# Gated-delta attention and ternary FFN on one core: v of chunk 4 ahead of chunk 1's output projection, chunk 4's gates and factors in the sixth FFN unit

## The diff under test

TensorE: v of chunk 4 is projected ahead of the output projection of chunk 1, chunk 6 is turned ahead of the broadcast of the first weight sums, and the broadcast of w3's sum comes one unit later. VectorE: the gates of chunks 0 and 1 are cut in two, with the reciprocal later; one weight sum moves from before chunk 0's masks to behind chunk 5's normalisation; the state and residual of chunk 0 move ahead of chunk 1's chain and masks; w3's last sum moves into the first FFN unit. Chunk 4's exponentials move from the end of the first group into the front, with a scratch of their own, and its gates and factors to the sixth unit (VectorE) and behind the rounding of w3 (GpSimd). ScalarE's weight sums stand in another order, with another scratch output for those of w3.

```diff
@@ -109,6 +109,7 @@
         abs_out = [w12T[:, DT * k:DT * k + DT, 2 * P:2 * P + SL // DT] for k in range(2)]
+        abs_out3 = [w12T[:, DT * k:DT * k + DT, H - 4 * P:H - 4 * P + SL // DT] for k in range(2)]
         late = xnT[:, :, :, :, :].rearrange("p a t b n -> p (a t b n)")
@@ -135,6 +136,12 @@
         scratch_front = [Scratch(w3T_flat[:, 8 * P * n:8 * P * (n + 1)]) for n in range(2)]
+        scratch_early = Scratch(w3T_flat[:, 14 * P:22 * P])
+        scratch_early.sp = w3T_flat[:, 16 * P:18 * P].rearrange("p (a n) -> p a n", a=2)
+        scratch_early.e_b = store[:, GATED, 3 * P:4 * P]
+        (scratch_early.e_d, scratch_early.z_pos, scratch_early.z_ln, scratch_early.u_1) = (
+            w3T_flat[:, n * P:(n + 1) * P] for n in range(18, 22))
+        scratch_early.z_abs = scratch_early.e_d
         scratch_late = [Scratch(w_nat[:, WN + at:WN + at + 8 * P]) for at in (XS_AT[2][1], T_END)]
@@ -244,7 +251,7 @@
         def scratch(c):
-            return (scratch_front if c < GATED else scratch_late)[c % 2]
+            return scratch_early if c == GATED else (scratch_front if c < GATED else scratch_late)[c % 2]
@@ -311,10 +318,11 @@
         R12_POOL, R3_POOL = (9, 10), range(2 * DT)
-        EXPS_AT = {11: (4,), 12: (5,), 13: (6,)}
+        EXPS_AT = {11: (5,), 13: (6,)}
         T_AT = {5: (3,), 6: (2,), 8: (4,), HT + 2: (1,)}
...
         LATE_GATES = (1, 6)
+        EARLY_AT = 5
         R3_CUT = (0, 5 * P, H)
@@ -516,6 +524,8 @@
                     sp_.wait_ge(stored, GATED)
+                if j == 8:
+                    sp_.wait_ge(stored, GATED + 1)
                 sp_.dma_start_transpose(w3T[:, j, :].rearrange("p (t n) -> p t n", t=DT), q3[:, j % QS, :]
@@ -735,8 +745,8 @@
                         round3(k)
-            gates(4)
-            fetch(4)
+                    gates(GATED)
+                    fetch(GATED)
             gates(5)
@@ -819,7 +829,7 @@
                 act.wait_ge(z_copied, c + 1)
-                if c > 1:
+                if c > 1 and c != GATED:
                     act.wait_ge(stored, c - 1)
@@ -833,7 +843,7 @@
                     act.wait_ge(abs_done, k - 1)
-                nc.scalar.activation(abs_out[k % 2], tiles(nat[n][:, q * SL:(q + 1) * SL]), ACT.Abs,
+                nc.scalar.activation((abs_out, abs_out3)[n // 2][k % 2], tiles(nat[n][:, q * SL:(q + 1) * SL]), ACT.Abs,
                                      accum_out=abs_part[:, n, q:q + 1]).then_inc(abs_done, 1)
@@ -930,30 +940,31 @@
             vcopy(3)
+            apply(5)
             absum(6)
-            apply(5)
             zcopy(4)
...
             evacuate_T(5)
+            vcopy(4)
             absum(7)
-            vcopy(4)
-            absum(8)
+            exps(4)
             apply(6)
...
             attn("xhi", 0)
+            guess2(1)
             vcopy(5)
-            guess2(1)
             apply(7)
...
             vcopy(6)
+            absum(8)
             sign12(1)
...
             vcopy(7)
+            sign12(2)
             absum(9)
-            sign12(2)
@@ -1163,12 +1174,18 @@
-            def gates(c):
+            def gate_sums(c):
                 s = scratch(c)
...
                 link(nc.vector.tensor_scalar(s.e_b, s.e_b, 1.0, None, ALU.add))
-                nc.vector.reciprocal(kept(c, 3, 4), s.e_b).then_inc(beta_ready, 1)
+
+            def beta(c):
+                nc.vector.reciprocal(kept(c, 3, 4), scratch(c).e_b).then_inc(beta_ready, 1)
+
+            def gates(c):
+                gate_sums(c)
+                beta(c)
@@ -1327,25 +1344,27 @@
             quick_stats(3)
+            gate_sums(0)
             apply(2)
-            gates(0)
+            beta(0)
             quick_apply(3, (0,))
...
             mean_var(4)
+            gate_sums(1)
             attn("chain0", 0)
             attn("chain1", 0)
-            gates(1)
-            absum(0)
+            beta(1)
             attn("masks", 0)
...
             mean_var(5)
+            attn("state", 0)
             attn("chain0", 1)
             attn("chain1", 1)
-            attn("state", 0)
+            attn("resid", 0)
             attn("masks", 1)
-            attn("resid", 0)
             apply(5)
+            absum(0)
             attn("state", 1)
@@ -1368,10 +1387,8 @@
             absum(10)
-            link(absum(11))
             round12(3)
             round12(4)
-            sum_up(1)
             round12(5)
@@ -1421,13 +1438,14 @@
                             attn(s, c)
-                        if u == HT:
-                            gates(4)
                         if u != HT + 2:
...
                             gates(c)
+                    if g == 0 and u == 0:
+                        link(absum(11))
+                        sum_up(1)
                     if u < HT:
@@ -1437,6 +1455,8 @@
                             round12(j)
+                        if u == EARLY_AT:
+                            gates(GATED)
                         if u == 1:
@@ -1731,11 +1751,11 @@
             turn(5)
+            project_v(4)
             attn("wo", 1)
-            project_v(4)
             project_z(5)
+            turn(6)
             spread(0)
-            turn(6)
             project_v(5)
@@ -1787,7 +1807,7 @@
                         attn(s, c)
-                    if g == 0 and u == 0:
+                    if g == 0 and u == 1:
                         spread(1)
```

## The program it belongs to

```python
# x: (2, 1024, 512); K = 64, V = 128, H = 1408
n = layernorm(x)
q, k, v = n @ Wq, n @ Wk, n @ Wv
beta, delta = sigmoid(n @ Wb + bb), softplus(n @ Wd + bd)
# for each step t:  S = beta[:, None] * S + delta[:, None] * (k v^T);  o = q S
x = x + o @ Wo
n = layernorm(x)
Q = lambda w: clip(round(w / (mean(abs(w)) + 1e-8)), -1, 1)
x = x + (sigmoid(n @ Q(w1).T) * (n @ Q(w2).T)) @ Q(w3).T
```

## The kernel as it stood

| what | value |
|---|---|
| time, median of 3 runs | 313.2 us (312.98 to 313.56) |
| profiled execution | 312.81 us, span 311.0 us |
| TensorE matmul busy | 304.1 us, 98% |
| VectorE busy | 254.7 us, 82% |
| ScalarE busy | 186.3 us, 60% |
| GpSimd busy | 183.0 us, 59% |
| granted TensorE clock | 1.00 of full speed |

### Profiler output for the unedited kernel

The page is one execution under the profiler, slowest core; times in us unless marked ns, Lnnn a source line. Parts: engine busy times, 40 slices in busy tenths (PEclk is TensorE's granted clock), DMA queues, the critical chain, the costliest instruction groups (busy, mean ns, idle before and its releaser), DMA issues.

```text
span 311.0 us, 7350 instructions
## 1 busy us (share of the span) xinstructions
PE 304.1 (98%) x2604; PEld 216.7 (70%) x2604; DVE 254.7 (82%) x555; ACT 186.3 (60%) x414; POOL 183.0 (59%) x424
## 2 busy tenths in 40 slices
PE   7999899999999999999999999999999999999996
PEld 5999669974545444478788644788876448888885
DVE  6889889899989999999788979497677845459985
ACT  3678896979886463636556444365655405776450
POOL 7298705489990486995475896753467302755400
PEclk9999999999999999999999999999999999999999
DMA  7999910575874407530000049100000790000003
GB/s 188 381 386 393 404 45 2 67 137 104 136 104 84 70 13 139 101 120 2 2 4 1 2 89 214 70 2 2 3 2 0 109 231 34 3 0 2 3 0 135
DMA packets 55412, 29.43 MB, mean 95 GB/s; under 512 B 46800, under 2 KB 48336, under 8 KB 55376
## 3 DMA queue, kind: packets, MB, share of 16 engines
q1 hardware_dynamic: 55056, 28.97, 36.9%
q10 hardware_dynamic: 320, 0.00, 0.1%
HBM read 13.89 MB, written 4.19 MB: 58 GB/s over the span
## 4 chain that ended last, share of the span: by engine, by line
PE 69%; DVE 16%; POOL 7%; issue 5%; ACT 2%; DVEq 0%; POOLq 0%; ACTq 0%
PE ffn L1885 23%; PE pd L1885 8%; PE ffn L1771 7%; PE pd L1800 6%; PE ffn L1800 6%; PE lev L1693 3%; PE lev L1814 3%; DVE X L1204 2%; PE ffn L1603 2%; PE pd L1628 2%; PE lev L1651 2%; DVE sc L1266 2%; DVE abs_part L1177 1%; PE oc L1814 1%; PE oc L1677 1%
## 5 line engine op out<-in xcount | busy, mean ns | idle before, releaser
L1885 PE MATMUL ffn<-w_nat,w12T 128*128 128x256 f16 x468 | 63.7, 273 | 0.2 <-DVE q L1450 0.2
L1885 PEld LDWEIGHTS ffn<-w_nat,w12T 128*128 128x128 f16 x468 | 45.0, 98 | 10.7 <-issue 2.6
L696 POOL TENSOR_TENSOR xnT<-xnT,q 128x256 f32<-128x256 f32 x28 | 21.9, 781 | 37.3 <-ACT xnT L1029 25.1
L1771 PE MATMUL ffn<-w_nat,w12T 128*128 128x512 f16 x176 | 39.3, 379 | 0.3 <-DMA w_nat<-x_all 0.2
L1800 PE MATMUL ffn<-w3T,w_nat 128*128 128x512 f16 x176 | 38.6, 379 | 0.0
L1885 PE MATMUL ffn<-w_nat 128*128 128x256 f16 x216 | 32.5, 273 | 0.0
L1800 PEld LDWEIGHTS ffn<-w3T,w_nat 128*128 128x128 f16 x176 | 17.2, 98 | 20.7 <-issue 0.6
L1771 PEld LDWEIGHTS ffn<-w_nat,w12T 128*128 128x128 f16 x176 | 16.8, 98 | 21.1 <-issue 1.9
L1450 DVE SCALAR_TENSOR_TENSOR q<-ffn,w_nat 128x256 f32<-128x256 f32 x33 | 14.0, 423 | 17.4 <-PE ffn L1885 17.1
L1885 PE MATMUL pd<-w_nat 128*128 128x256 f16 x180 | 27.0, 273 | 0.0
L1603 PE MATMUL ffn<-xnT,w_proj 128*128 128x256 f32 x112 | 25.8, 383 | 0.0
(11 more groups left out here) (243 smaller groups left out, 716.2 us busy)
## 6 DMA issues: line engine op xcount, KB each, us to landing
x_sb<-in_L_attn_x_dram SPq DMA_DIRECT2D x16, 256.0 KB, 7.3
out_dram<-x_sb SPq DMA_DIRECT2D x15, 256.0 KB, 2.6
w_nat<-in_L_ffn_w_dram SPq DMA_DIRECT2D x2, 1536.0 KB, 13.0
w_nat<-in_L_ffn_w_dram SPq DMA_DIRECT2D x2, 1408.0 KB, 14.4
w_nat<-in_L_ffn_w_dram SPq DMA_DIRECT2D x2, 1280.0 KB, 14.0
w_proj<-in_L_attn_Wv_dram SPq DMA_DIRECT2D x1, 256.0 KB, 5.1
wo<-in_L_attn_Wo_dram SPq DMA_DIRECT2D x1, 256.0 KB, 13.7
out_dram<-x_sb SPq DMA_DIRECT2D x2, 128.0 KB, 1.7
```

The source lines that it names most:

```text
L696: nc.gpsimd.tensor_tensor(hid_f32(g, u)[:, HP:2 * HP], sig[:, u % 2, HP:2 * HP], up[:, u % 2, HP:2 * HP], ALU.mult).then_inc(pool_hid, 1)
L1771: done = nc.tensor.matmul(bank[n % 3][:, :], w12T[:, a * DT + t, u * P:(u + 1) * P], xT(g)[:, part, t, :], start=t == 0 and part == 0, sto ...
L1885: done = nc.tensor.matmul(out[:, 0:HP], weights[:, t, u * P:(u + 1) * P], tokens[:, part, t, :], start=first and t == 0 and part == 0, sto ...
```

## Timing with the edit

Run time stayed within half a per cent, up by 0.37%.

The changed kernel takes 314.45 us (median of 6 runs, 314.33 to 314.55) against 313.29 us before. The ratio is 1.0037, with a 95% interval of 1.0026 to 1.0047: slower by 1.2 us. The profiled execution has a span of 312.7 us, where that of before has 311.0 us.

What follows compares the result with a forecast made beforehand. TensorE was taken to bound the whole stretch that the change touches. Savings of 0.7 + 0.4 + 0.4 us, less 0.2 us not passed on, made 1.3 us, so 311.9 us, range 310.9 to 313.3.

Steps and rivals of the forecast that it cites:

- Chunk 4's gates and factors in the sixth FFN unit: Chunk 4's first scan products: VectorE's chain is ready early, so TensorE's wait goes, saving 0.4 us.
- The way to the other side: First FFN group: VectorE's added work makes hidden tiles late, TensorE waits some 2 us, 314.0 us; chance of slower 0.13.
- Added on TensorE: nothing.: Whole stretch touched by the change: no new work or wait on TensorE, so no cost in the sum.
- The weight sum ahead of chunk 0's masks: Before product "o" of chunk 0: moving VectorE's 1.56 us reduction behind later work saves about 0.7 us.
- fill the wait for oT: Chunk 1's output projection: 1.95 us of v of chunk 4 covers ScalarE's copy wait of 0.5 us, saving 0.4 us.
- The VectorE chain was to move up: Chunk 1's transposed tokens between front and FFN: their chain comes earlier; 0.2 us taken off for what is not passed on.

Runs made afterwards that it cites:

- Chunk 4's part alone: Kernel before with only chunk 4's exponentials moved into the front and its gates and factors moved earlier: 315.04 us against 313.34 us, ratio 1.0056.
- reordered front: Changed kernel with chunk 4's exponentials, gates and factors as in the kernel before, keeping the front's reordering and w3's last sum in the first unit: 312.53 us, ratio 0.9978.

## Looking back

### Why the prediction was wrong

The forecast was 311.9 us, 0.4% faster; the chip gave 314.45 us against 313.29 us, 0.37% slower. The main cause is an order in GpSimd's list: the gates and factors of chunk 4 now stand ahead of the second normalisation of chunk 2, which a hidden tile of the FFN hangs on. GpSimd idles 5.39 us at the gates, because VectorE has not done its half, and gates and factors then hold it until 107.7 us. There the normalisation starts, instead of at 101.9 us; VectorE stands 1.03 us for it, and TensorE waits 1.85 us for the tile. Moving the items, with the same work, moved the time: with VectorE's gates one FFN unit earlier the kernel took 312.86 us, in the place of the change 314.45 us, one unit later 318.60 us, where GpSimd idled 9.71 us and VectorE stood 3.54 us for the normalisation. With GpSimd's factors alone put back behind the first group's list it took 313.14 us.

Point by point:

- Chunk 4's gates and factors in the sixth FFN unit were to save the wait of 0.4 us before its levels. This is the step that failed. That wait did go, but I priced the move by what it freed and not by what now stands behind it. Chunk 4's part alone, put into the kernel before, took 315.04 us against 313.34 us: a term of +1.7 us where I had -0.4 us. GpSimd's idle of 8.20 us ahead of the normalisation looked like room. It was not: the gates need VectorE's half, which came at 98.94 us, and gates and factors then took 8.4 us (99.32 to 107.7 us), past the 101.9 us at which the normalisation used to start. With the factors alone moved back, 1.3 us of the loss went away. The trace of before held the warning: the normalisation stood next in GpSimd's list, at 101.93 us, and I did not read that list forward from the new place.
- The way to the other side was to be VectorE in the first FFN group, with late hidden tiles that cost some 2 us, 314.0 us. The place, the symptom and the size were right, the engine behind it was only partly right, and the chance of 0.13 for a slower kernel was far too low. VectorE's own part is real: its gates stand ahead of the hidden tiles. With the factors moved back, waits of 0.19 and 0.63 us stayed, and the kernel was 0.6 us slower than the reordered front alone although 0.4 us before chunk 4's levels was saved. That makes an estimate of about 1.0 us, most likely VectorE's, beside 1.3 us for GpSimd's block.
- "Added on TensorE: nothing." Two waits came in the changed kernel: 0.54 us before chunk 7's projection, for VectorE's copies of its turned tiles (they end at 61.38 us, and the projection starts at 61.48 us), and 0.52 us for w3's sum, which the change had put into the first FFN unit.
- The weight sum ahead of chunk 0's masks was to cost 0.7 us. The wait went as forecast, but undoing the move cost nothing: with that sum put back into the reordered front the kernel took 312.58 us, against 312.53 us with it moved.
- v of chunk 4 was to fill the wait for oT, 0.4 us. The wait went, and undoing this too cost nothing: with the output projection first again the reordered front took 312.37 us, and the wait before chunk 7's projection was no longer in its list. What TensorE wins in the middle of the front it gives back some 16 us later.
- The VectorE chain was to move up, since the residual fills an idle. I used this only as the reason why the rest would be passed on. The front's gain needs it: the reordered front alone took 0.8 us less than before, and with the residual behind the masks again it took 313.72 us, 0.4 us more than before. Yet in the kernel before, the residual alone gained nothing measurable (313.16 against 313.28 us): the idle came back as 0.95 us ahead of the state. So the gain is a joint one of several moves, and which others it needs stays open.

The kernel with the lowest median is the reordered front with chunk 4 left as before and the output projection first: 312.37 us, ratio 0.9966 (0.9954 to 0.9978) to the kernel before. Its interval overlaps that of the reordered front alone (0.9969 to 0.9987).

### What to carry to other kernels

When work is moved forward in the list of an engine, price the first critical item behind its new place, not only the item that it frees: note when its last input arrives, add its length, and compare with the time at which that item starts now. A large idle in an engine off the critical path is room only from the moment at which the inputs are there. And where two engines alternate near full load, look for where a wait comes back before counting it as gained: here two waits of TensorE, 0.7 and 0.45 us, went, and 0.54 and 0.52 us stood elsewhere.

### What the runs showed of the hardware

VectorE and GpSimd slow each other. VectorE's chain of chunk 3, six products of two tensors each (128x256), took 2.72 us in the traces where GpSimd's rounding had ended and none of its two-input instructions had begun, the changed kernel among them. It took 3.22 us in the kernel before, where one rounding instruction of GpSimd (tensor_scalar, 128x768) ran beside its start, and that instruction took 1.65 us instead of 0.90 us. It took 3.56 us where GpSimd's gates (tensor_tensor, 128x128) ran beside it, in all three kernels with VectorE's gates one unit earlier. The other way round, with the gates one unit earlier, GpSimd's small copy of 128x16 took 1.68 us, as long as VectorE's difference of two rounded weight tiles (128x2816) beside it, where the copies before it took 0.20 us (timeline):

```profile
97.58 0.20 POOL L632 COPY tmk<-tot 128x32 f32<-128x32 f32 x1
...
97.89 1.65 DVE L1401 TENSOR_TENSOR w_nat<-w12T 128x2816 f16<-128x2816 f16 x1
97.91 1.68 POOL L631 COPY tmk<-tot 128x16 f32<-128x16 f32 x1
```

The Trainium skill, page "SBUF — State Buffer", section "SBUF: two separate sides", says that VectorE and GpSimd share a pair of ports which an instruction holds whole, and that a VectorE operation with two SBUF inputs contends for it with a GpSimd operation that reads SBUF. The copy agrees: it ends with VectorE's instruction, at 99.6 us. The chain agrees that the two contend, but not that one engine stands for the whole recorded length of the other's instruction: five of GpSimd's instructions, of 0.45 to 0.52 us each or 2.5 us together, fell into its 3.56 us and cost it 0.84 us. No run here varied this alone, so the 0.84 us on the chain is seen in the traces and not isolated.
